# Causal attention: the multiplication of the exponentials by gate over sum moves from GpSimd to VectorE

## The edit

VectorE issues the same multiplication, on the same tiles, right behind the instruction that makes the factor, with a wait for that factor's own semaphore count; GpSimd's loop is gone. The semaphore `q_pn` is now raised by VectorE.

```diff
-            def p_weigh(u, b):
-                wait(pool, q_fc, 2 * u + 2)
-                pool.tensor_tensor(p_ex[b], p_ex[b], p_fc[b][:].unsqueeze(2).broadcast_to([P, 2 * E, P]), ALU.mult).then_inc(q_pn, 1)
-
-            def stages3(s, b, on):
-                if on(0):
-                    p_weigh(s, b)
-
-            pairs(stages3, -1, U + 4)
...
                 dve.tensor_tensor(p_fc[b][:], p_ri[b][:], g_w[:, 2 * E * u:2 * E * (u + 1)], ALU.mult).then_inc(q_fc, 1)
+                wait(dve, q_fc, 2 * u + 2)
+                dve.tensor_tensor(p_ex[b], p_ex[b], p_fc[b][:].unsqueeze(2).broadcast_to([P, 2 * E, P]), ALU.mult).then_inc(q_pn, 1)
```

## The program it belongs to

```python
att = jnp.einsum('btd,bsd->bts', qe, ke) * scale
att = _masked_softmax(att, mask[None])               # causal
ys.append(jnp.einsum('bts,bsd->btd', att, ve))       # for each of 3 experts
...
w_e = jnp.sum(jax.nn.one_hot(top_i, E) * top_w[..., None], axis=-2)
combined = (ys * w_e[..., None]).reshape(Bx, Tx, Cx)
return combined @ Wp + bp                            # then h + this
```

## The kernel as it stood

| | |
|---|---|
| median of 3 runs | 252.92 us (252.45 to 254.38) |
| profiled execution | 252.59 us, span 249.7 us |
| busy over the span: PE, DVE, ACT, POOL | 215.5, 188.6, 154.2, 127.6 us |
| the same from 220 to 225 us, of 5.00 us | 5.00, 3.66, 3.21, 1.47 us |
| granted TensorE clock from 195 to 245 us | 1.00 |
| the multiplication on GpSimd (L641) | 8 times, 1,469 ns each, first start at 210.5 us, last at 239.5 us |
| one steady round, factor (L1495) to factor | 221.79 to 226.28 us |

### One profiled run, no edit

The page is one execution under the profiler, slowest core; times in us unless marked ns, Lnnn a source line. Parts: engine busy times, 40 slices in busy tenths (PEclk is TensorE's granted clock), DMA queues, the critical chain, the costliest instruction groups (busy, mean ns, idle before and its releaser), DMA issues.

```text
span 249.7 us, 6423 instructions
## 1 busy us (share of the span) xinstructions
PE 215.5 (86%) x2140; PEld 150.3 (60%) x2140; DVE 188.6 (76%) x603; ACT 154.2 (62%) x437; POOL 127.6 (51%) x160
## 2 busy tenths in 40 slices
PE   4906685998999999999999888797999986999983
PEld 4703343555666666666666554446999973677762
DVE  7745869899798989999998656148789658768761
ACT  0200354777988898899988886203767857566520
POOL 6789887565586767553442154015365532332420
PEclk9975559579999999999999999999999999999998
DMA  3664022111212222110000000100000000011111
GB/s 76 203 142 75 5 51 32 16 37 16 50 33 42 35 42 47 34 35 17 18 18 1 18 20 16 34 17 0 3 0 1 3 1 0 3 63 34 42 54 63
DMA packets 11436, 8.72 MB, mean 35 GB/s; under 512 B 3144, under 2 KB 10988, under 8 KB 11405
## 3 DMA queue, kind: packets, MB, share of 16 engines
q0 software_dynamic: 3024, 3.25, 7.0%
q1 hardware_dynamic: 7388, 4.58, 6.7%
q10 hardware_dynamic: 992, 0.51, 0.8%
HBM read 4.98 MB, written 1.77 MB: 27 GB/s over the span
## 4 chain that ended last, share of the span: by engine, by line
PE 50%; POOL 14%; DVE 11%; ACT 10%; issue 10%; DMA 2%; POOLq 0%; ACTq 0%; DVEq 0%
PE psB L1586 6%; PE psS L1651 5%; PE psS L1597 4%; PE psAC L1571 4%; POOL word L428 3%; PE psT L1614 3%; POOL qks L543 3%; PE psD L1628 3%; ACT qks L705 3%; PE psAC L1940 2%; PE psAC L1576 2%; PE psT L1873 2%; PE psS L1873 2%; PE psS L1910 2%; PE psAC L1943 2%
## 5 line engine op out<-in xcount | busy, mean ns | idle before, releaser
L1163 DVE TENSOR_REDUCE nmx<-psS 128x4 f16<-128x512 f32 x48 | 32.9, 686 | 5.1 <-PE psS L1597 4.8
L543 POOL TENSOR_TENSOR qks<-unit,qks 128x384 f16<-128x384 f32 x16 | 14.8, 925 | 35.4 <-ACT qks L705 35.4
L720 ACT ACTIVATE et<-psT 128x512 f32<-128x512 f32 x48 | 28.7, 598 | 3.5 <-PE psT L1615 2.5
L710 ACT ACTIVATE qkt<-psB 128x512 f16<-128x512 f16 x48 | 28.8, 600 | 3.0 <-PE psB L1586 2.8
L438 POOL DMA_INDIRECT word<-pos_type_d,ids_c x15 | 24.5, 1636 | 3.4 <-issue 3.1
L1571 PE MATMUL psAC<-wi_f,xt 128*128 128x288 f32 x64 | 24.0, 506 | 1.4 <-ACT xt L671 1.4
L641 POOL TENSOR_TENSOR et<-et,p_fc 128x768 f32<-128x768 f32 x8 | 11.8, 1469 | 23.9 <-DVE p_fc L1495 23.9
L1586 PE MATMUL psB<-ident_h,qks 128*128 128x128 f16 x192 | 19.9, 229 | 2.2 <-POOL qks L543 1.3
L428 POOL DMA_INDIRECT word<-in_word_emb,ids_w x16 | 16.3, 1021 | 4.3 <-issue 3.2
L1628 PE MATMUL psD<-et,vaug 128*32 128x128 f32 x384 | 18.4, 290 | 0.1
L1614 PE MATMUL psT<-nmt,mm_lhs 64*128 64x128 f16 x192 | 17.2, 225 | 1.1 <-ACT et L720 0.6
(11 more groups left out here) (223 smaller groups left out, 597.9 us busy)
## 6 DMA issues: line engine op xcount, KB each, us to landing
hb<-h1t SPq DMA_DIRECT2D x16, 96.0 KB
out<-sq SPq DMA_DIRECT2D x8, 192.0 KB, 2.0
wi_f<-in_w_in SPq DMA_DIRECT2D x1, 288.0 KB
word<-in_word_emb,ids_w POOLq DMA_INDIRECT x16, 3.2
word<-pos_type_d,ids_c POOLq DMA_INDIRECT x15, 3.6
pos_type_d<-pos_type ACTq DMA_DIRECT2D x1, 192.0 KB, 3.5
w_f<-in_w_qk SPq DMA_DIRECT2D x1, 192.0 KB
wi_r<-in_w_in SPq DMA_DIRECT2D x2, 70.9 KB
```

What stands on the lines that cost most here:

```text
L710: act.activation(qkt[b][:, g, :, :].rearrange("p a n -> p (a n)"), trb, ACT.Copy).then_inc(s_qkt, 1)
L720: act.activation(et[b][:, 2 * g:2 * g + 2, :, :].rearrange("q j p c -> q p j c"), psT[:, :, 0:2 * P].rearrange("q p (j c) -> q p j c", j=2 ...
L1163: dve.tensor_reduce(dst, psS[:, :, 0:2 * P].rearrange("q p (j c) -> q p j c", j=2), AX.X, ALU.max, negate=True).then_inc(s_mx, 1)
```

## A guess before measuring

TensorE was taken to bound the causal part, with VectorE's in-order queue closing a 5.1 us loop after the change. Five rounds at 3.2 us, the drain's 1.0 and a fill of zero to 0.3 lost gave +4.2, about 257.0 us (255.0 to 258.2).

## On the chip

New time over old: 1.011, so slower.

The changed kernel takes 256.05 us (median of 18 runs, 254.79 to 257.64), the kernel before 253.49 us in runs on the same chips. The ratio is 1.011, with a 95% interval from 1.0085 to 1.0135: slower by about 2.8 us (0.011 of 253.49).

A forecast was written before the change was run, and what follows sets the result against it.

The forecast's parts named there:

- GpSimd's time: Steady rounds: GpSimd's 1.47 us for the multiplication were hidden, since the transposes that need them come later.
- five rounds: Steady rounds of the causal part: the product starts some 0.64 us later in each, costing 3.2 us over five.
- the loop: Steady round: product, scores, transposes, two VectorE copies, next reciprocal form a closed chain needing about 5.1 us.
- the slack: Steady round: about 0.4 us by which the residual addition can slip before the product with the values starts later.
- the push: VectorE's queue: the moved multiplication delays the residual addition by 1.03 us, 0.97 us of work plus waiting for the factor.
- the drain: End of the causal stage: the residual addition itself is on the path, so another 1.0 us is added in full.
- the fill: Stage start: shorter multiplication saves some 0.5 us each of two times, but later maxima and exponentials make zero to 0.3 lost.
- the f16 rate: Moved multiplication on VectorE: 768 elements at the rate of its f16 row, 557 ns, instead of the estimated 0.97 us.
- The strongest way to not slower: At the f16 row's rate a round loses 0.25 us, drain 0.6, fill gains 1.4: 253.3 us; within 1% had chance 0.15.

## Afterwards

### Why the prediction was right, and where its sum was too large

**The cause.** The 2.8 us are lost because VectorE's queue is in order and the moved multiplication stands ahead of the residual addition. The product of the probabilities with the values must wait for that addition, since it writes a PSUM bank that the addition reads. (Only its second part, the records into psAC, writes there; in the kernel's text the wait stands ahead of the first part too, and no run moved it.) With the multiplication moved behind the addition, and nothing else altered, the kernel took 253.45 us, 1.0007 times the kernel before (0.9979 to 1.0035), against 1.011 (1.0085 to 1.0135) for the change. A steady round, from one factor (gate over sum) to the next, went from 4.89 back to 4.48 us.

The Trainium skill (PSUM — Partial Sum Buffer, PSUM bank collisions raise a hardware error) says that such accesses must be kept apart by semaphores by bank and quadrant, not by address. The kernel holds the product back by a semaphore; what this costs when the reader is late is 0.33 us of TensorE's idle time per round in the changed kernel's trace. No run here shows a collision.

**Right: GpSimd's time was hidden in the steady rounds.** The prediction said that 1.47 us taken from GpSimd would gain nothing there. In the kernel before TensorE was busy for all 4.49 us of a round. And when VectorE multiplied idle elements in the same place while GpSimd still did the real multiplication, five rounds took 23.95 us, against 23.93 us in the changed kernel, where GpSimd does nothing.

**Right: the loop, not the sum of VectorE's work.** The prediction said that what stands behind the multiplication in VectorE's queue matters more than the sum of its work. VectorE is idle for 0.82 us of a round in the changed kernel, and with the addition put ahead of the multiplication it fits all its work into a round of 4.48 us. The prediction's side remark that VectorE alone would need about 4.6 us a round was too high: it is busy for 3.97 us of that round. How the 4.6 us were reached is not said; the durations of its records in a round of the kernel before add up to 3.70 us, though it is busy for only 3.38 us there, so adding the multiplication's 0.97 us to the former would give such a figure.

**Right: the slack.** The prediction read about 0.4 us between the earliest and the actual start of the product with the values, in the kernel before. From the addition's start at 222.09 us plus the 0.70 us that lie between addition and product where they follow directly, the product could have started at 222.79 us; it started at 223.16, so 0.37 us. Half of the multiplication pushed the addition back by 0.38 us and cost a round nothing (4.49 us).

**Mis-sized: the push.** The prediction took the estimated 0.97 us and 0.06 us of waiting, 1.03 us, as the delay of the addition. The duration was right (0.958 us), but the delay was 0.77 us: the addition starts 1.07 us after the start of the factor in the changed kernel, and 0.30 us after it in the kernel before. Two things were missed. The next instruction on VectorE starts 0.87 us after the multiplication's start, ahead of the end of its record. And in the kernel before the addition did not follow the factor at once: 0.13 us lie between them, which by the trace's times were a wait for the projection (it ended at 222.04 us, the addition started at 222.09). The multiplication fills that wait now: it starts 0.03 us behind the factor. The projection in the kernel before:

```profile
221.44 0.60 PE L1943 MATMUL psAC<-wp_f,p_yt 64*128 64x192 f32 x4
```

With 0.77 us the sum comes out: 0.77 - 0.37 = 0.40 us for a round, measured 0.34 to 0.41 us, 1.95 us for five rounds instead of the 3.2 forecast; 0.77 us in the drain (the end of the stage, where the addition is on the path) instead of 1.0.

The Trainium skill (VectorE: DVE Perf Modes, The DRAIN you can't avoid) says that the next operation does not start until the pipe is empty, except for one that is not held, which starts earlier. The trace bears out the exception here: 0.87 us from start to start for a record of 0.96 us.

**Nearly right: the fill.** The start of the stage, from the first factor to the third, was counted as zero to 0.3 us lost, since the maxima and exponentials behind the multiplication come later. The first transposes did start earlier, 1.21 us after the factor instead of 1.77; the first interval between factors became 0.22 us shorter and the second 0.07 us longer, so 0.15 us in all were saved.

**Not borne out: the f16 rate.** The strongest way to not slower had the multiplication run at the rate of an f16 row, 0.56 us for 768 elements. It ran at the f32 rate of its neighbours, 0.958 us. But its consequence can be seen: where VectorE multiplied only 384 elements, which takes 0.56 us, the loss was gone (ratio 1.0005, 0.997 to 1.0041): the rounds lost nothing, and 0.38 us more in the drain stood against 0.63 us less in the fill.

Added up, the traces' own terms for the stage, fill, five rounds and drain, give -0.15 + 1.95 + 0.77 = +2.57 us; the forecast was 0 + 3.2 + 1.0 = +4.2. (252.92 and 4.2 make 257.1, which was given as about 257.0.) The median of 256.05 us lies in the range of 255.0 to 258.2 us, 0.95 us below the figure of 257.0. That closeness is in part luck: the runs of the kernel before, taken beside it, came out at 253.49 us and not at the 252.92 us that the forecast added to. The outcome held likeliest, slower by over 1% (0.81), was only just met: the interval of the ratio reaches down to 1.0085. Nearly all of the 1.6 us by which the sum was too large is the size of the push, 1.25 us in the five rounds and 0.23 us in the drain; the rest is the fill.

With the addition put first, the trace of the stage still shows 36.94 us against 36.44 in the kernel before, which the timed runs can't tell from nothing. 0.44 us of it lie at the end: there the maxima, and with them ScalarE's exponentials, come later behind the multiplication, and the projection waits for a copy that ScalarE makes behind the exponentials (it starts 1.85 us after the product instead of 1.51). What stays open is why the last sum of the gate's logits, ahead of the stage, starts at 206.13 us in the changed kernel's profile and at 205.34 us in that of the kernel before, and whether the timed loss holds any of it.

### What to carry to other kernels

Before work is moved to a faster engine, look at what stands behind it in that engine's queue, and at how much slack the consumer of *that* has. Here the loss was the push minus the slack (0.77 less 0.37 us), in every round, although the engine had idle time left and the moved work itself was done sooner. Read the push from start to start, not from durations, and take off the wait that the pushed instruction already had. If the moved work itself isn't urgent, put it behind the instruction that another engine waits for, and then look at what it pushes back there: here the maxima, which cost nothing in the steady rounds and some 0.4 us at the end.

### What the runs showed of the hardware

GpSimd's multiplication of 768 f32 elements, 1.47 us in the kernel before, took 2.24 us in all eight units when VectorE ran one of its own with two operands in SBUF from 0.04 us earlier; VectorE's took 0.96 us with or without it. The Trainium skill (SBUF — State Buffer, Who interferes with whom) says that a VectorE instruction with two SBUF inputs contends with a GpSimd instruction that reads SBUF. The Trainium skill (SBUF — State Buffer, SBUF: two separate sides) says that the one that starts first gets the shared port pair for the whole instruction, and the other fully blocks. The trace agrees as to who lost; the 0.77 us that GpSimd lost are less than the 0.92 us that VectorE's instruction still ran beside it.

In the same run TensorE was busy for 1.01 of 3 us, idle for 1.95 us of them in one piece while it waited for GpSimd, and in the next 4 us its mean granted clock was 0.57, close to the lower of its two levels (1.2 of 2.4 GHz): the two f32 records of one scores product took 1.06 us there and 0.60 us later. In the changed kernel, where the idle time ahead of the same transposes was 0.61 us, and in the one before (1.17 us), the clock stayed at 1.00 from 210 to 217 us. The first transposes came 0.77 us late, and the first two intervals between factors grew by 2.09 us in all, so the late release was followed by more than its own length. That the wait brought the clock down was not tested by a run of its own.
